# A graph transformer block on one core: earlier clears and gathers, a first layer norm in three groups, and column-tiled Gram products

## The chip, the cores and the metric

The kernel runs on one core of a Trainium2 chip. The metric is the device time of one execution in microseconds (us). PE is the matrix engine, DVE the vector engine, ACT the scalar engine, POOL the GpSimd engine and SP the engine that issues most of the plain DMAs.

## The reference

3125 nodes of 256 features, 53,125 edges sorted by their target (25,000 in both directions, and a loop at each node), and three blocks:

```python
xn = _layernorm(x)
# graph attention, 8 heads of 32: softmax over a node's incoming edges
x_proj = (xn @ W).reshape(n, 8, 32); alpha = einsum(x_proj, a_src / a_dst)
att = softmax_over_incoming_edges(alpha_src[row] + alpha_dst[col])
gnn = segment_sum(att * x_proj[row], col)
# Taylor attention of second order, all nodes with all nodes, 8 heads of 32
q, k, v = xn @ Wqkv.T + b        # q, k normalised to length one per head
kv_mod = einsum('bhni,bhnj,bhne->bhije', kn, kn, vN)     # sums over all nodes
kv = einsum('bhnd,bhne->bhde', kn, vN)
y = 0.5 * qn qn kv_mod + scale**2 * qn kv + scale**4 * vsum;  y = y / y_norm
x = x + gnn + y @ Wproj.T + bproj
# feed forward with one of 8 experts per node
h = gelu(layernorm(x) @ W1 + b1);  e = argmax(softmax(h @ Wg + bg))
x = x + prob_e * (h @ Wd[e] + bd[e])
```

`y_norm` needs, among others, the sum over all nodes of kn kn^T (the Gram matrix of the normalised keys) and the sum of kn, for each head.

## The kernel before, in words

The nodes are 25 tiles of 125 rows. Each engine runs a program written by hand; the order of the work on an engine is the order of its code, and semaphores (`wait_ge`, `then_inc`) join the engines. Five stages follow each other.

**First layer norm.** x comes in five DMAs of five tiles each (`x_in`). DVE takes statistics (`row_stats`), forms the variances of tiles 0 to 14 in one group and of 15 to 24 in a second (`layer_norm_var`), ACT takes the roots, DVE finishes (`layer_norm_rstd`) and writes `xn` (`normalise`, four buffers). PE turns each tile (`a_turn`, L1190), ACT copies it to `xnT_all`, and two tiles behind PE multiplies it by eight columns (`a_alpha`, L1196), which gives the attention logits.

**Table.** When all logits are there (`a_al`), DVE, PE (L1210, L1213) and DVE again find their maximum and ACT takes the exponentials. For each of 13 pairs of tiles PE multiplies by W (L1223), DVE scales (L813), and DVE and ACT split the result into three bf16 parts (L824, L829). SP stores each pair to `table` in DRAM; `tab_out` counts the stores.

**K stage** (tiles of keys). For tile t PE makes q, k and v (`k_front`, L1264, L1266); DVE adds the bias (`k_bias`, L892, L893), sums the squares that ACT makes (`k_sums`, L898), and in `k_features` normalises k into `kd` (L912, L914) and into a PSUM bank (L913), q into `q_row` (L917), and then forms all products of two components of k, `kkx`, in one instruction of 4352 elements per row (L922). ACT's `k_keep` copies `kd` to `kkx` and to `kc` (L611, L612). PE's `k_back` multiplies v by `kkx` (L1276, L1281) and `kc` by itself (L1285, L1286) and adds this to three PSUM banks (4, 5 and 6), which three matmuls by a zero matrix (L1249) have cleared. `laid_out` writes out the order of these pieces tile by tile.

Between them run the **gathers**: POOL fetches the table's row of each edge's source (L524, 416 gathers of 128 rows, two for each quarter of a "set" of 1024 edges, in eight slots each of two buffers, so that at most 16 are ahead of PE), PE adds them up by target with a one-hot matrix (`g_part`, L1238, L1243), DVE adds the result to `acc` and `wsum` in SBUF at a column that it first loads from memory into a register (`g_add`: load L849, sums L853 and L855). 22 of the 52 sets lie in the K stage, dealt out in quarters by `K_QUARTERS`; `k_adds` on DVE is the place of the sums. In the same memory as `acc` and `wsum` lay the table's source `tb_all`, so `clear_sums`, in the order of tile 0, waits for `tab_out`, clears `acc` on DVE (L882) and `wsum` on ACT, branches over a slow path for widely spread edges that isn't taken (`if_spread`, L366), and raises `redo_over`. POOL waits for `redo_over` ahead of its first gather, and PE ahead of `k_back` of tile 0.

**Q stage, D stage, experts.** Their code does not change. They use the K stage's sums, from L933 on.

## Time and profile before

| | before |
|---|---|
| median of 3 runs | 985.63 us (984.82 to 988.3) |
| the profiled execution | 985.34 us |
| its span, first to last instruction | 983.5 us |
| PE, DVE, ACT, POOL busy | 86%, 57%, 34%, 49% of the span |
| granted PE clock, mean | 0.938 of full speed |

The engines' busy shares are means over stages that differ: in the first 20 us nearly nothing but DMA works, in the K stage (about 92 to 340 us) DVE has the most to do, from then on PE. The time that is outside the span is 1.84 us. One row of the engines' busy tenths in 40 slices of 24.6 us each shows it:

```
PE   2994678888888779999999898999999936999995
DVE  5476788888888734354463555555555361333332
PEclk9997799999999979999999998899999956999998
```

### The profile page before, as it was taken

What the parts mean: (1) busy time and instruction counts of PE and PEld (TensorE: products, weight loads), DVE (VectorE), ACT (ScalarE), POOL (GpSimd) and SP (SyncE); (2) the same over time, 40 slices, a digit from 0 to 9 for tenths busy, and PEclk for the clock granted to TensorE, in tenths of its full rate; (3) what the DMA queues carried; (4) which work ended last, traced back from release to release, by engine and by line L of the source; (5) the groups of instructions that cost most, each with busy time, mean ns of one, the idle gap of its engine ahead of it and who ended that gap; (6) DMA issues with size and microseconds to landing.
All of it is one profiled execution on the core that took longest, in us unless ns stands there. A gap on an engine that the chain in (4) does not pass through costs nothing.

```text
span 983.5 us, 19735 instructions
## 1 busy us (share of the span) xinstructions
PE 845.5 (86%) x7379; PEld 549.7 (56%) x7380; DVE 561.4 (57%) x1082; ACT 331.5 (34%) x694; POOL 478.2 (49%) x537
## 2 busy tenths in 40 slices
PE   2994678888888779999999898999999936999995
PEld 2982345555555444434545445656565526888885
DVE  5476788888888734354463555555555361333332
ACT  1343343444445324344444341243434300111110
POOL 1000577776777747777777673644300002454442
PEclk9997799999999979999999998899999956999998
DMA  9033365655665698665655553678725502544520
GB/s 227 10 105 98 102 164 161 162 153 145 161 156 154 160 245 251 161 164 156 162 151 161 134 156 99 201 220 257 222 87 181 178 1 92 162 134 146 172 76 1
DMA packets 62414, 145.72 MB, mean 148 GB/s; under 512 B 12596, under 2 KB 34440, under 8 KB 62202
## 3 DMA queue, kind: packets, MB, share of 16 engines
q0 software_dynamic: 32768, 103.58, 38.4%
q1 hardware_dynamic: 29562, 40.99, 14.4%
q8 instruction: 56, 0.92, 0.4%
q14 instruction: 28, 0.23, 0.1%
HBM read 125.35 MB, written 25.14 MB: 153 GB/s over the span
## 4 chain that ended last, share of the span: by engine, by line
PE 63%; issue 19%; DVE 12%; DMA 3%; ACT 2%; DVEq 1%; SPq 0%; POOL 0%; POOLq 0%; ACTq 0%
PE pairsum L1515 10%; PE bank L1238 6%; PE pairsum L1341 5%; PE bank L1351 5%; PE pairsum L1439 4%; DVE kkx L922 3%; PE pairsum L1264 3%; PE bank L1387 3%; PE bank L1505 2%; PE bank L1243 2%; PE pairsum L1276 2%; PE bank L1196 2%; PE bank L1223 2%; DMA hs<-hidden,ix 2%; PE bank L1276 2%
## 5 line engine op out<-in xcount | busy, mean ns | idle before, releaser
L524 POOL DMA_INDIRECT rows<-table,src_sb x416 | 401.4, 965 | 298.3 <-issue 109.7
L1515 PE MATMUL pairsum<-Wd_sb,hsT 128*128 x512 | 118.5, 385 | 0.5
L922 DVE TENSOR_TENSOR kkx<-bank,kd 125x4352 f32<-125x4352 f32 x25 | 117.3, 4692 | 0.9
L1238 PE MATMUL bank<-onehot,rows 128*128 128x72 bf16 x1968 | 93.5, 200 | 19.4 <-DVE wsum L855 12.7
L1238 PEld LDWEIGHTS bank<-onehot,rows 128*128 128x128 bf16 x1968 | 79.4, 101 | 48.7 <-issue 42.4
L1515 PEld LDWEIGHTS pairsum<-Wd_sb,hsT 128*128 128x128 f32 x512 | 95.5, 191 | 16.3 <-issue 4.1
L1439 PE MATMUL pairsum<-W_sb,dxs 128*125 128x512 f32 x200 | 96.1, 608 | 0.0
L661 ACT ACTIVATE Fb<-pairsum 128x1000 f32<-128x1000 f32 (+1 forms) x56 | 48.2, 912 | 83.9 <-PE pairsum L1341 83.9
L707 ACT ACTIVATE hsT<-bank 128x512 f32<-128x512 f32 x32 | 19.1, 597 | 159.2 <-PE bank L1505 159.2
L661 ACT ACTIVATE Fa<-pairsum 128x1000 f32<-128x1000 f32 (+1 forms) x56 | 48.2, 912 | 61.9 <-PE pairsum L1341 61.9
L1173 DVE TENSOR_TENSOR t<-pairsum,bd_bc 128x256 f32<-128x256 f32 x32 | 13.6, 425 | 92.0 <-PE pairsum L1515 92.0
L547 POOL DMA_INDIRECT out<-so,ix x32 | 32.9, 1027 | 58.9 <-DVE so L1176 56.9
L537 POOL COPY ix<-order_i 128x1 int32 (+1 forms) x32 | 6.3, 197 | 111.8 <-issue 111.6
L1341 PE MATMUL pairsum<-qT_all,sums 32*128 32x500 f32 (+1 forms) x448 | 59.0, 597 | 1.9 <-DVE wsum L855 1.9
L1067 DVE TENSOR_TENSOR hp<-pairsum,b_bc 125x512 f32<-125x512 f32 x50 | 34.6, 692 | 45.2 <-PE pairsum L1439 45.2
L1276 PE MATMUL pairsum<-kkx,qkv 125*32 125x512 f32 x200 | 31.3, 701 | 30.3 <-DVE kkx L922 15.9
L1264 PE MATMUL pairsum<-WqkvT_sb,xnT_all 128*125 128x512 f32 x100 | 49.0, 614 | 6.4 <-issue 5.3
L679 ACT ACTIVATE h<-hp 125x512 f32<-125x512 f32 x50 | 31.1, 629 | 66.1 <-DVE hp L1067 66.0
L1439 PEld LDWEIGHTS pairsum<-W_sb,dxs 128*125 128x125 f32 x200 | 34.4, 191 | 26.5 <-issue 26.5
L540 POOL DMA_INDIRECT hs<-hidden,ix x32 | 33.0, 1030 | 27.4 <-POOL ix L537 27.4
L624 ACT ACTIVATE onehot<-iota_bf,doff 128x72 bf16<-128x72 bf16 x176 | 45.6, 341 | 0.7
L978 DVE RECIPROCAL rnn<-nn 128x500 f32<-128x500 f32 (+1 forms) x14 | 41.1, 2932 | 0.0
(263 smaller groups left out, 1446.4 us busy)
## 6 DMA issues: line engine op xcount, KB each, us to landing
hidden<-h SPq DMA_DIRECT2D x25, 448.0 KB
Wd_sb<-in_Wd SPq DMA_DIRECT2D x8, 1024.0 KB, 8.8
rows<-table,src_sb POOLq DMA_INDIRECT x416
table<-tb_all SPq DMA_DIRECT2D x12, 346.5 KB
x_all<-in_x SPq DMA_DIRECT2D x5, 560.0 KB
mixo<-in_x SPq DMA_DIRECT2D x5, 560.0 KB
hidden<-mixo SPq DMA_DIRECT2D x25, 112.0 KB
hidden<-h SPq DMA_DIRECT2D x25, 52.0 KB
```

The source lines that it names most:

```text
L524: pool.indirect_dma_start(out=rows[:, v // 4 % 2, m % SLOTS, :], out_offset=None, in_=table, in_offset=bass.IndirectOffsetOnAxis(ap=src_sb ...
L624: ins = act.activation(onehot[:, b, j, 0:WIN], iota_bf[:, 0:WIN], ACT.Abs, bias=doff[:, j:j + 1], scale=-1.0)
L661: act.activation(F[s % 2][:, 2 * half:2 * half + 2, 0:n], over(pairsum[:, :], 128, 1024 * half, [[512, 2], [1, n]]), ACT.Square).then_inc( ...
L922: dve.tensor_tensor(over(kkx[b][:, :, :], P, 0, [[KROW, H], [D, FD], [1, D]]), over(B[7][:, :], P, 0, [[D, H], [0, FD], [1, D]]), over(kd[ ...
L978: dve.reciprocal(rnn[:, g, 0:n], nn[:, g, 0:n]).then_inc(q_rn, 1)
L1238: pe.matmul(into[:, EP * c:EP * c + WIN], rows[:, b, j, low * C + 128 * c:low * C + 128 * c + 128], onehot[:, b, j, 0:WIN], start=(j == 0 ...
L1264: pe.matmul(B[2][0:P, :], xnT_all[:, k, t * P:(t + 1) * P], WqkvT_sb[:, k, 0:512], start=(k == 0), stop=(k == 1))
L1276: pe.matmul(B[4 + g][D * hq:D * hq + D, :], v[:, D * h:D * h + D], kkx[b][:, h, 0:512], start=False, stop=False, skip_group_check=True)
L1341: ins = pe.matmul(B[1 + hq][:, 0:n], sums[D * hq:D * hq + D, G, :], qT_all[D * hq:D * hq + D, g, t0 * P:t0 * P + n], start=True, stop=True)
L1351: ins = pe.matmul(psN[g][D * hq:D * hq + D, 0:n], Mpair[:, g, G, D * hq:D * hq + D], F[s % 2][:, hq, 0:n], start=False, stop=(G == QT - 1) ...
L1439: ins = pe.matmul(B[3 + hf][0:P, :], dxs[:, b, k, :], W1_sb[:, k, 512 * hf:512 * hf + 512], start=(k == 0), stop=(k == 1))
L1515: ins = pe.matmul(B[2 + b % 2][:, 0:C], hsT[:, b % 2, k // 4, 128 * (k % 4):128 * (k % 4) + 128], Wd_sb[:, k, ds(col, C)], start=(k == 0), ...
```

## The change

1. The first layer norm has three groups: tiles 0 to 4, 5 to 14 and 15 to 24. The first needs only the first x DMA. Two small memsets (`hmax`, `top`) and the product for the eight columns change places with it.
2. The three matmuls that clear banks 4, 5 and 6 stand ahead of the two small products for the maximum, which move from bank 6 to bank 2; before, they stood behind the table's products.
3. `clear_sums` is taken out of tile 0: DVE and ACT wait for `tab_out` and clear ahead of the K stage's first tile. PE takes its branch there too, and waits for `redo_over` only ahead of the first gathered quarter.
4. POOL's gathers wait for `tab_out` and no longer for `redo_over` (on the path that is taken).
5. In `k_features` DVE writes the normalised k once, to the PSUM bank; ACT's `k_keep` makes the two parts of `kd` from there, and DVE's large product waits for it (`k_kd`). `g_add` moves from behind the bias to behind `q_row`.
6. `kc` gets a column of ones per head. The Gram products are eight, one per head, with 32 columns of weights and 33 moving columns, in place of two of 128 by 128 and two of one column, and their readers behind the K stage use the smaller blocks.

```diff
-            pool.wait_ge(tab_out, 32 * PAIRS)
...
-            pool.wait_ge(redo_over, 1)
+                pool.wait_ge(redo_over, 1)
+            pool.wait_ge(tab_out, 32 * PAIRS)
...
-            root(1, 0, 15)
-            for t in range(10):
+            root(1, 0, 5)
+            for t in range(4):
                 keep(t)
-            root(2, 15, T)
...
             def k_keep(t, b, i):
                 act.wait_ge(k_kn.sem, k_kn.done(t))
+                act.wait_ge(k_kkv.sem, k_kkv.ago(t, 1))
+                kn = over(B[7][:, :], P, 0, [[D, H], [1, D]])
+                act.activation(kd[:, :, 0:D], kn, ACT.Copy)
+                act.activation(kd[:, :, D:48], over(B[7][:, :], P, 0, [[D, H], [1, 16]]), ACT.Copy).then_inc(k_kd, 1)
+                act.wait_ge(k_kd, t + 1)
                 act.wait_ge(k_acc.sem, k_acc.ago(t, 2))
                 act.activation(kkx[b][:, :, KW:KW + D], kd[:, :, 0:D], ACT.Copy)
-                act.activation(over(kc[:, b, :], P, 0, [[D, H], [1, D]]), kd[:, :, 0:D], ACT.Copy).then_inc(k_kc.sem, 1)
+                act.activation(kc[:, b, :, 0:D], kd[:, :, 0:D], ACT.Copy).then_inc(k_kc.sem, 1)
...
-
-            def clear_sums(t, b, i):
-                if t == 0:
-                    act.wait_ge(tab_out, 32 * PAIRS)
-                    act.activation(wsum[:, :], over(iota_bf[:, :], 128, 0, [[0, NACC]]), ACT.Copy, scale=0.0).then_inc(acc_clear, 1)
+            act.wait_ge(tab_out, 32 * PAIRS)
+            act.activation(wsum[:, :], over(iota_bf[:, :], 128, 0, [[0, NACC]]), ACT.Copy, scale=0.0).then_inc(acc_clear, 1)
...
-            for c in range(3):
-                row_stats(c)
+            row_stats(0)
             link(dve.memset(normeps[:, H:], 1e-24))
-            layer_norm_var(0, 15)
+            layer_norm_var(0, 5)
+            row_stats(1)
             link(dve.memset(normeps[:, 0:H], (1e-12 / SCALE) ** 2))
+            layer_norm_rstd(1, 0, 5)
+            for t in range(4):
+                normalise(t)
             dve.wait_ge(w_in, 32)
             link(dve.tensor_tensor(wa_prod[:, :, :], W_sb[:, :, 0:C], over(asrc_bc[:, :], 128, 0, [[0, 2], [1, C]]), ALU.mult))
-            layer_norm_rstd(1, 0, 15)
-            for t in range(4):
-                normalise(t)
             for k in range(2):
                 ins = dve.tensor_reduce(W_sb[:, k, C:XW], over(wa_prod[:, :, :], 128, k * C, [[D, H], [1, D]]), AX.X, ALU.add)
             ins.then_inc(head_cols, 1)
-            for t in range(4, 7):
+            row_stats(2)
+            link(dve.memset(hmax[:, :], 0.0))
+            layer_norm_var(5, 15)
+            normalise(4)
+            layer_norm_rstd(2, 5, 15)
+            for t in range(5, 8):
                 normalise(t)
             row_stats(3)
-            for t in range(7, 10):
+            for t in range(8, 11):
                 normalise(t)
             row_stats(4)
...
-            link(dve.tensor_reduce(top[:, :], B[6][0:32, 0:P], AX.X, ALU.max))
+            link(dve.tensor_reduce(top[:, :], B[2][0:32, 0:P], AX.X, ALU.max))
...
+                link(dve.memset(kc[:, b, :, D:D + 1], 1.0))
...
-            def clear_sums(t, b, i):
-                if t == 0:
-                    dve.wait_ge(tab_out, 32 * PAIRS)
-                    dve.memset(acc[:, :, :], 0.0).then_inc(acc_clear, 1)
-                    dve.wait_ge(acc_clear, 2)
-                    with if_spread(dve):
-                        pipeline(dve, ET, 4, (redo_onehot, 2), (redo_add, 0))
-                        dve.wait_ge(r_acc.sem, r_acc.done(ET - 1))
-                    dve.sem_inc(redo_over, 1)
+            dve.wait_ge(tab_out, 32 * PAIRS)
+            dve.memset(acc[:, :, :], 0.0).then_inc(acc_clear, 1)
+            dve.wait_ge(acc_clear, 2)
+            with if_spread(dve):
+                pipeline(dve, ET, 4, (redo_onehot, 2), (redo_add, 0))
+                dve.wait_ge(r_acc.sem, r_acc.done(ET - 1))
+            dve.sem_inc(redo_over, 1)
...
                 dve.wait_ge(k_rn.sem, k_rn.done(t))
                 dve.wait_ge(k_kkv.sem, k_kkv.ago(t, 1))
-                dve.wait_ge(k_kc.sem, k_kc.ago(t, 1))
-                k_rnb = over(rn[:, :], P, H, [[1, H], [0, D]])
-                dve.tensor_tensor(kd[:, :, 0:D], over(qkv[:, b, :], P, C, [[D, H], [1, D]]), k_rnb, ALU.mult)
-                dve.tensor_tensor(over(B[7][:, :], P, 0, [[D, H], [1, D]]), over(qkv[:, b, :], P, C, [[D, H], [1, D]]), k_rnb, ALU.mult)
-                dve.tensor_tensor(kd[:, :, D:48], over(qkv[:, b, :], P, C, [[D, H], [1, 16]]),
-                                  over(rn[:, :], P, H, [[1, H], [0, 16]]), ALU.mult)
+                dve.tensor_tensor(over(B[7][:, :], P, 0, [[D, H], [1, D]]), over(qkv[:, b, :], P, C, [[D, H], [1, D]]),
+                                  over(rn[:, :], P, H, [[1, H], [0, D]]), ALU.mult).then_inc(k_kn.sem, 1)
                 dve.wait_ge(k_qt.sem, k_qt.ago(t, 2))
                 dve.tensor_tensor(over(q_row[:, b, :], P, 0, [[D, H], [1, D]]),
                                   over(qkv[:, b, :], P, 0, [[D, H], [1, D]]), over(rn[:, :], P, 0, [[1, H], [0, D]]),
-                                  ALU.mult).then_inc(k_kn.sem, 1)
-                dve.wait_ge(k_kn.sem, k_kn.done(t))
+                                  ALU.mult).then_inc(k_qn, 1)
+                k_adds(t - 1)
+                dve.wait_ge(k_kd, t + 1)
                 dve.wait_ge(k_acc.sem, k_acc.ago(t, 2))
                 dve.tensor_tensor(over(kkx[b][:, :, :], P, 0, [[KROW, H], [D, FD], [1, D]]),
                                   over(B[7][:, :], P, 0, [[D, H], [0, FD], [1, D]]),
                                   over(kd[:, :, :], P, 0, [[48, H], [1, FD], [1, D]]), ALU.mult).then_inc(k_kkv.sem, 1)
-            def k_adds(n, b, i):
-                for u in ended(K_QUARTERS[n - 1]) if n else ():
+            def k_adds(r):
+                for u in ended(K_QUARTERS[r - 1]) if r >= 1 else ():
                     g_add(u, u % 2, u // 2)
-            laid_out(T, 2, (k_bias, 1), (k_adds, 0), (k_sums, 1), (k_features, 1), (clear_sums, 1))
+            laid_out(T, 2, (k_bias, 1), (k_sums, 1), (k_features, 1))
+            k_adds(T - 1)
 
...
+                dve.tensor_scalar(ksum[:, g:g + 1], accC[:, 132 + 33 * g + D:132 + 33 * g + D + 1], SCALE ** 2 / N, None, ALU.mult)
+                link(dve.scalar_tensor_tensor(over(Mgram[:, g, :], 128, 0, [[D, 4], [1, D]]), over(accC[:, :], 128, 132 + 33 * g, [[0, 4], [1, D]]),
+                                              0.5 / N, over(headmask[:, :], 128, 0, [[D, 4], [1, D]]), ALU.mult, ALU.mult))
...
+            pe.wait_ge(consts, 1)
+            for bnk in (4, 5, 6):
+                pe.matmul(B[bnk][:, :], Mdiag[:, 0, :], over(Mdiag[:, :, :], 128, 0, [[0, 4], [1, 128]]), start=True, stop=True)
             pe.wait_ge(a_top, 1)
-            pe.transpose(B[6][0:32, 0:P], hmax[:, :], ident[0:P, 0:P]).then_inc(a_topT, 1)
-            pe.wait_ge(consts, 1)
+            pe.transpose(B[2][0:32, 0:P], hmax[:, :], ident[0:P, 0:P]).then_inc(a_topT, 1)
             pe.wait_ge(a_diag, 1)
-            pe.matmul(B[6][0:P, 128:128 + H], rones[0:32, 0:P], topdiag[:, 0:H], start=True, stop=True).then_inc(a_max, 1)
+            pe.matmul(B[2][0:P, 128:128 + H], rones[0:32, 0:P], topdiag[:, 0:H], start=True, stop=True).then_inc(a_max, 1)
...
-            pe.wait_ge(consts, 1)
-            for bnk in (4, 5, 6):
-                pe.matmul(B[bnk][:, :], Mdiag[:, 0, :], over(Mdiag[:, :, :], 128, 0, [[0, 4], [1, 128]]), start=True, stop=True)
...
                 for g in range(2):
-                    kn = kc[:, b, 128 * g:128 * g + 128]
-                    pe.matmul(B[6][:, 132 + 129 * g:132 + 129 * g + 128], kn, kn, start=False, stop=False, skip_group_check=True)
-                    ins = pe.matmul(B[6][:, 132 + 129 * g + 128:132 + 129 * g + 129], kn, kkx[b][:, 0, 576:577],
-                                    start=False, stop=False, skip_group_check=True)
+                    for hq in range(4):
+                        h = 4 * g + hq
+                        ins = pe.matmul(B[6][D * hq:D * hq + D, 132 + 33 * g:132 + 33 * g + 33], kc[:, b, h, 0:D], kc[:, b, h, :],
+                                        start=False, stop=False, skip_group_check=True)
                 ins.then_inc(k_acc.sem, 1)
...
-            def redo_first(t, b, i):
-                if t == 0:
-                    pe.wait_ge(span_int, 1)
-                    with if_spread(pe):
-                        pipeline(pe, ET, 2 * SLOTS, (redo_tile, 0))
-                    pe.wait_ge(redo_over, 1)
+            pe.wait_ge(span_int, 1)
+            with if_spread(pe):
+                pipeline(pe, ET, 2 * SLOTS, (redo_tile, 0))
...
                 for u, part in K_QUARTERS[n]:
+                    if u == 0 and part == 0:
+                        pe.wait_ge(redo_over, 1)
                     g_part(u, u % 2, u // 2, part)
-            laid_out(T, 2, (k_back, 0), (q_turn, 0), (k_front, 2), (redo_first, 1), (k_sets, 0))
+            laid_out(T, 2, (k_back, 0), (q_turn, 0), (k_front, 2), (k_sets, 0))
```

Where it moves instructions, at three places. First DVE at one tile of the K stage with sums to add; `bank` is the PSUM bank of the normalised k, `base_row` the column, `acc` and `wsum` the gathered sums. Before:

```order
L849 TENSOR_LOAD base_row
L849 ISA x2
L853 ISA [waits g_acc,g_quarter]
L853 TENSOR_TENSOR acc<-acc,pairsum 128x2x72
...
L855 TENSOR_TENSOR wsum<-wsum,pairsum 128x72
L898 TENSOR_REDUCE ss<-sq 125x16 [waits k_mx,k_sq]
...
L907 TENSOR_TENSOR rn<-rcp,normfac 125x16 [waits k_rc]
L912 TENSOR_TENSOR kd<-qkv,rn 125x8x32 [waits k_kc,k_kkv,k_rn]
L913 TENSOR_TENSOR bank<-qkv,rn 125x256
L914 TENSOR_TENSOR kd<-qkv,rn 125x8x16
L917 TENSOR_TENSOR q_row<-qkv,rn 125x256 [waits k_qt]
L922 TENSOR_TENSOR kkx<-bank,kd 125x8x544 [waits k_acc,k_kn]
```

Now:

```order
L920 TENSOR_TENSOR rn<-rcp,normfac 125x16 [waits k_rc]
L923 TENSOR_TENSOR bank<-qkv,rn 125x256 [waits k_kkv,k_rn]
L926 TENSOR_TENSOR q_row<-qkv,rn 125x256 [waits k_qt]
L863 TENSOR_LOAD base_row
L863 ISA x2
L867 ISA [waits g_acc,g_quarter]
L867 TENSOR_TENSOR acc<-acc,bank 128x2x72
L869 REGISTER_ALU
L869 TENSOR_TENSOR wsum<-wsum,bank 128x72
L932 TENSOR_TENSOR kkx<-bank,kd 125x8x544 [waits k_acc,k_kd]
```

Two of the four small products have gone, and the register load and the two sums stand between `q_row` and the large product, which waits for `k_kd` (ACT's copies).

DVE around the clear of `acc`. Before, in the order of tile 0:

```order
L917 TENSOR_TENSOR q_row<-qkv,rn 125x256 [waits k_qt]
L922 TENSOR_TENSOR kkx<-bank,kd 125x8x544 [waits k_acc,k_kn]
L882 MEMSET acc 128x6506 [waits tab_out]
L366 TENSOR_LOAD span_i [waits acc_clear]
L366 ISA x2
L366 COMPARE_AND_BRANCH
```

Now, behind the small memsets of the K stage and ahead of the first bias; the second piece is what stands behind the branch:

```order
L878 MEMSET kc 125x8 [waits dve_chain]
L877 MEMSET kkx 125x8x2 [waits dve_chain]
L878 MEMSET kc 125x8 [waits dve_chain]
L895 MEMSET acc 128x6506 [waits dve_chain,tab_out]
L367 TENSOR_LOAD span_i [waits acc_clear]
L367 ISA x2
L367 COMPARE_AND_BRANCH
...
L897 UNCONDITIONAL_BRANCH [waits r_acc]
L905 TENSOR_TENSOR qkv<-pairsum,bqkv_bc 125x512 [waits k_acc,k_mm]
L906 TENSOR_TENSOR qkv<-pairsum,bqkv_bc 125x256
L911 TENSOR_REDUCE ss<-sq 125x16 [waits k_mx,k_sq]
```

The clear, the load of `span_i` and the branch are the same instructions, one tile earlier.

PE behind the last logits (L1196 before, L1207 now). Before:

```order
L1196 MATMUL bank<-W_sb,xnT_all 125x8
L1210 MATMUL bank<-ident,hmax 32x125 [waits a_top]
L1213 MATMUL bank<-topdiag,rones 125x8 [waits a_diag,consts]
L1223 MATMUL bank<-W_sb,xnT_all 125x256 x4
L1223 MATMUL pairsum<-W_sb,xnT_all 125x256 x4
...
L1223 MATMUL bank<-W_sb,xnT_all 125x256 [waits a_y]
L1223 MATMUL bank<-W_sb,xnT_all 125x256
L1249 MATMUL pairsum<-Mdiag 128x512 [waits consts]
L1249 MATMUL bank<-Mdiag 128x512 x2
L1264 MATMUL pairsum<-WqkvT_sb,xnT_all 125x512 [waits k_qkv,kkx_ones,c_in]
```

Now:

```order
L1207 MATMUL bank<-W_sb,xnT_all 125x8
L1222 MATMUL pairsum<-Mdiag 128x512 [waits consts]
L1222 MATMUL bank<-Mdiag 128x512 x2
L1224 MATMUL pairsum<-ident,hmax 32x125 [waits a_top]
L1226 MATMUL pairsum<-topdiag,rones 125x8 [waits a_diag]
L1236 MATMUL bank<-W_sb,xnT_all 125x256 x4
L1236 MATMUL pairsum<-W_sb,xnT_all 125x256 x4
```

The three clearing matmuls (`Mdiag`, 512 columns) have moved ahead of the two products for the maximum.

## Rows read from the trace of the kernel before

**Rows 1.** The chain of waits, 0 to 150 us: start, duration (us), what.

```profile
23.35 0.51 PE pairsum L1190 x2
...
50.23 3.71 PE bank L1223 x8
...
56.65 3.45 PE bank L1223 x16
```

**Rows 2.** The timeline, DVE, 10 to 24 us: start, duration, engine, line, operation, idle before.

```profile
10.61 1.73 DVE L748 BATCH_NORM_STATS2 st_all<-x_all 125x6 f32<-125x256 f32 x5 [2.51 <-DMA x_all<-in_x]
...
13.42 1.73 DVE L748 BATCH_NORM_STATS2 st_all<-x_all 125x6 f32<-125x256 f32 x5 [1.08 <-DMA x_all<-in_x]
...
17.23 0.25 DVE L741 RECIPROCAL delta<-rstd 125x15 f32<-125x15 f32 x1
...
17.94 1.38 DVE L752 TENSOR_SCALAR xn<-x_all,rstd,nmr 125x256 f32<-125x256 f32 x4
...
19.24 0.74 DVE L766 TENSOR_REDUCE W_sb<-wa_prod 128x8 f32<-128x256 f32 x2
```

**Rows 3.** The timeline, 44 to 62 us, PE and DVE.

```profile
48.56 0.39 PE L1210 MATMUL bank<-ident,hmax 125*32 125x125 f32 x1 [0.46 <-DVE hmax L799]
...
54.05 0.69 DVE L813 TENSOR_TENSOR yw<-bank,w 125x512 f32<-125x512 f32 x1 [3.21 <-PE bank L1223]
...
56.68 0.69 DVE L813 TENSOR_TENSOR yw<-pairsum,w 125x512 f32<-125x512 f32 x1 [1.95 <-PE pairsum L1223]
```

**Rows 4.** The instructions of line 366: duration min/median/max (ns), first and last start.

```profile
L366 POOLq TENSOR_LOAD <-span_i x1: 499/499/499, 84.5 to 84.5; - x1
```

**Rows 5.** The timeline, 74 to 112 us.

```profile
87.41 0.69 DVE L892 TENSOR_TENSOR qkv<-pairsum,bqkv_bc 125x512 f32<-125x512 f32 x1 [4.95 <-PE pairsum L1266]
...
92.65 4.69 DVE L922 TENSOR_TENSOR kkx<-bank,kd 125x4352 f32<-125x4352 f32 x1
...
98.64 5.48 DVE L882 MEMSET acc<- 128x6506 f32 x1 [1.30 <-issue]
...
105.85 0.69 DVE L892 TENSOR_TENSOR qkv<-pairsum,bqkv_bc 125x512 f32<-125x512 f32 x1 [1.73 <-issue]
...
105.97 1.15 POOL L524 DMA_INDIRECT rows<-table,src_sb  x1 [99.27 <-DVEq L887]
...
110.62 4.69 DVE L922 TENSOR_TENSOR kkx<-bank,kd 125x4352 f32<-125x4352 f32 x1
```

**Rows 6.** The timeline, DVE, one tile of the K stage.

```profile
199.17 4.69 DVE L922 TENSOR_TENSOR kkx<-bank,kd 125x4352 f32<-125x4352 f32 x1
...
203.78 0.68 DVE L892 TENSOR_TENSOR qkv<-pairsum,bqkv_bc 125x512 f32<-125x512 f32 x1
...
205.86 0.69 DVE L898 TENSOR_REDUCE ss<-sq 125x16 f32<-125x512 f32 x1 [0.72 <-ACT sq L603]
...
207.33 0.18 DVE L907 TENSOR_TENSOR rn<-rcp,normfac 125x16 f32<-125x16 f32 x1
...
207.88 0.43 DVE L913 TENSOR_TENSOR bank<-qkv,rn 125x256 f32<-125x256 f32 x1
...
208.87 4.69 DVE L922 TENSOR_TENSOR kkx<-bank,kd 125x4352 f32<-125x4352 f32 x1
```

**Rows 7.** The timeline, ACT, the same tile.

```profile
204.93 0.38 ACT L596 ACTIVATE qT_all<-pairsum 128x250 f32<-128x250 f32 x1 [2.12 <-DVE qkv L893]
...
206.79 0.22 ACT L606 ACTIVATE nrm<-ss 125x16 f32<-125x16 f32 x1 [0.96 <-DVE ss L901]
```

**Rows 8.** The instructions of line 922, all tiles.

```profile
L922 DVE TENSOR_TENSOR kkx<-bank,kd x25: 4691/4692/4694, 92.6 to 335.5; 125x4352 f32<-125x4352 f32 x25
```

**Rows 9.** The instructions of line 849, the column of the sums.

```profile
L849 DVEq TENSOR_LOAD <-base_row x52: 302/306/503, 121.4 to 734.9; - x52
```

**Rows 10.** The timeline, PE, the first of the Gram products of one tile.

```profile
206.00 0.49 PE L1285 MATMUL bank<-kc 125*128 125x128 f32 x2
```

**Rows 11.** Busy time and granted clock by stretch: start:end, length, busy (instructions), clock, DMA.

```profile
340.00:342.00 2.00, 2.00 (x17) 0.52 (x18) 0.57 (x3) 0.00 (x0) 1.39 (x3) 0.50 0.56 165
```

33 lines of the change are left out of this document (18 added, 15 removed).

## The prediction, made before the changed kernel was run

> **What bounds the kernel now.** I read the chain of waits first, since it says stage by stage which engine the end hangs on, then the timeline where the chain changes engines, then one steady tile, and last the single lines.
>
> In the first 20 us nothing but DMA and statistics runs: DVE waits for x, and the third x DMA ends its wait at 13.42 [rows 2]. From 20 us to 48 us PE is the bound: it turns a tile and multiplies it by eight columns, tile 5's turn begins at 23.35, and each tile takes 1.15 us (a turn of 0.51, then 0.64) [rows 1]. At 48.56 the product for the maximum starts, and the table follows; its first scaling waits 3.21 us for PE and its second 1.95 [rows 3]. From there DVE has no gap to the end of the table. In the K stage the period is DVE's: 25 large products between 92.6 and 335.5 [rows 8], 9.70 from one to the next in the tile of rows 6 (199.17 to 208.87) and 9.78 in the mean of the last 23 periods, from 110.62 on. That tile shows what a period is made of: bias, a wait for ACT's squares (0.72), two hand-overs with ACT for the norms, four small products of which the first starts right behind `rn`, and 4.69 us of `kkx` [rows 6]. The sums of the gathered rows stand in the wait for ACT and cost nothing today. Between tile 0 and tile 1 the period is not 9.70 but 17.97 (92.65 to 110.62): there lie the clear of 5.48, the 1.30 ahead of it and the 1.73 behind it [rows 5]. POOL sees the table's last store at 84.5 at the latest, when its branch loads a register [rows 4], yet its first gather runs at 105.97, after 99.27 us without work [rows 5].
>
> **The start.** DVE can do the second statistics at 10.61 to 12.34, then the root's three small operations (17.23 to 17.94, so 0.71) and four normalisations (1.30 from start to the next operation), and stands at 14.4. What lies between the third statistics' end (15.15) and 17.94 is one group's variance, the product for the eight columns and one 0.71: 2.79 in all. The change has the same three there, now for the second group, plus the two reductions (0.65), the third statistics (1.7) and one normalisation (0.35): 19.9 for the normalisation of tile 5, and about 0.6 to its turn, 20.5 [rows 2]. Before it is 23.35 [rows 1]. PE keeps its 1.15 per tile from there, so the logits end 2.85 us sooner; I take 2.6, because the third group's variance then stands about 0.2 in PE's way.
>
> **The clearing matmuls.** They were free: behind the table PE had nothing to do until DVE's last memsets. Now they stand between the logits and the maximum. The clock row reads full speed there, but durations tell more: the eight records of 256 columns of the table's first pair take 3.71 us, and 16 of the same shape 3.45 from 56.65 on [rows 1]. So a record takes 0.43 at 1.2 GHz and 0.215 at 2.4 GHz, and the rise came 5.7 us after the first of them. Six records of 512 columns cost 2.6 us at full and 5.1 at half speed. The logits are done 0.4 ahead of the 48.56 of the product for the maximum [rows 3], so 2.6 sooner the clears start at 45.5. They end at 50.6 at half speed throughout; with a rise at some 49.7 it is 50.2. The product for the maximum then starts at 50.2, which is 1.65 later than before, and the first pair's products at 51.7. But these then run at full speed: the first pair is done at 53.4, the second at 55.2, and DVE's second scaling starts there and not at 56.68 [rows 3]. From that one on DVE has no gap, so the table ends **1.5 us sooner** (bounds: 2.1 of loss, if the clears bring no rise, which is rival B; 2.6 of gain, if it comes in the middle of the clears).
>
> **The clear and tile 0.** The last store is seen at 84.5 less 1.5, at 83.0 [rows 4]. Clear 5.48 and branch 1.73 [rows 5] put the first bias at 90.3, where it was at 87.41. From bias to `kkx` it is 5.24 as before (ACT's table load is in it), less 0.1 for the new hand-over: 95.4. Tile 1's bias follows 4.69 later at 100.1, its `kkx` 4.77 later still (105.85 to 110.62), less 0.1: 104.8 against 110.62, **5.8 us sooner**. That is the 8.5 us of clear taken out from between the tiles, less the 2.9 that tile 0 starts later, and small change. The cover is gone for the stores' latency: each us by which the last store lands later is a us of the end. PE's two first fronts and its own branch fit in the time of the clear.
>
> **The steady tile.** `rn` ends at 207.51. Today the bank's product starts at 207.88 and `kkx` at 208.87 [rows 6]. Now the bank's product comes right behind `rn`, 207.54 to 207.97. ACT needs about 0.04 to start (as in rows 6 and 7, where the norm follows the sums), and copies 256 and 128 elements per row: 0.38 for 250 elements from a bank, the next one starting 0.28 behind it, and 0.22 for 16 [rows 7], so 0.3 for the second; 0.62 together, and 0.03 back: 208.67. Meanwhile DVE writes `q_row` (207.88 to 208.30), loads the column (0.31 [rows 9], with its two register steps about 0.7 from issue) and adds, both sums taking 0.36 to the next operation: 208.80. The load can start while `q_row` runs, as it runs under `kkx` today. So 0.2 are gained in a tile without sums and 0.07 in one with: 20 of the 23 periods from tile 1 on have sums, 3 have none, which gives **2.0 us**. Bounds: if the load begins only behind `q_row`, `kkx` starts at 209.37 and each tile with sums loses 0.5, 10 us in all; if the sums were fully hidden, 0.2 x 23 are 4.6 us of gain. I take 2.0, near the hidden end, because the load's own row shows it at 121.4 while the engine is in the `kkx` of 121.3.
>
> **The Gram products.** Two records of 128 columns take 0.49 [rows 10]; there are two such pairs in each tile and two pairs of single columns, about 0.9 in all. Sixteen passes of 33 columns, a quarter of that width, I put at 0.35 (an estimate). PE gets 0.55 us of room in each of 25 tiles, 14 us of its time, at no gain, since it waits for `kkx` at the end of each. The one place where it counts is the last tile: the K stage's sums are read behind it. There PE ran at 1.2 GHz, since it had idled before (340 to 342 us, granted 0.50) [rows 11]. The products save up to 1.1 there. But PE, no longer waiting for gathers, is through with the tile before sooner and idles longer, so it stays slow for longer; that gives the same back. I set 0, bounds 1 of loss and 2.5 of gain.
>
> **The earlier gathers.** They start at about 83.2 instead of 105.97. All 16 that the buffers hold are in by 104, and PE's first quarter of a set comes at about 115. In the first tiles PE then doesn't wait for rows; DVE didn't wait for these waits before, so nothing is gained. From the Q stage on both kernels are where PE's reading sets the pace.
>
> **Sum.** 5.8 + 2.0 + 0 = 7.8 us. 985.34 less 7.8 is 977.5 for a profiled execution, and the median stands 0.29 above it: **977.8 us**.
>
> One page speaks against the change. The Trainium skill, SBUF — State Buffer, section "SBUF: two separate sides", says that DVE and GpSimd share a pair of ports, which whoever comes first holds for the whole instruction while the other stands still. No row here has a clear beside a gather. By that rule the clear could start up to one gather's preparation later and the sum would be about 1 us less, 978.8; a gather held up by the clear would cost nothing, because the lead of 16 is complete before it is wanted.
>
> **The rivals.**
> *A, the freed PE gives more.* For it: the clock row of the last tile, and that three of the 23 periods are about 0.3 longer than the rest. If PE enters the last tile at 2.4 GHz, that stretch is 2.5 us shorter, and a smooth stage gives 0.5 more: 974.8. Against it: the last tile's wait is DVE's time, which nothing shortens.
> *B, the clock doesn't rise during the clears.* Then the clears end at 50.6, the product for the maximum starts 2.1 later than before, and the first two pairs run as slowly as before: the table ends 2.1 later and not 1.5 sooner, and 3.6 us of the gain are gone: 981.4. For it: through 28 us of small matmuls it hadn't risen. Against it: the clears are as dense as the products under which it rose.
> *C, slower: the register load is exposed.* One mechanism, at DVE's `q_row` in 20 tiles: 0.5 us each is 10 us, and without the 1.4 gained there: 985.6 - 5.8 - 0.6 + 10 = 989.2. It decides from 0.32 us per tile on. For it: behind the clear the same kind of load and branch takes 1.73. Against it: row 9's 0.31 and the load under `kkx`.
> *D, only the clear pays.* The hand-over through ACT takes as long as the two products it replaces, and the clear starts about 1 later beside a gather. 985.6 - 5.8 + 1 = 980.8.
>
> **How the numbers follow.** Forecast 48% (its own range 974.5 to 981), A 17%, B 11%, C 9%, D 15%. The measurement tells about 0.5%, so the lines are 980.7 and 990.6. Faster: the forecast's cases nearly whole, A, and a third of B and D, and a third of B and D, 0.70. Slower by over 0.5%: the worse part of C, 0.06. Within: 0.24. by over 0.5%: the worse part of C, 0.05. Within: 0.24. The range of 8 in 10 is 972.5 to 985.5: it takes in A, B and D and leaves out C and the far ends of the unknown costs.
>
> **What would show it.** In the profile of the changed kernel: tile 5's turn at 20.5; the product for the maximum at 50.2 and the table's second scaling at 55.2; the clear at about 83.1 and the second `kkx` at 104.8; periods of 9.63 with sums and 9.50 without, and the load of the column starting before `q_row` ends; the first gather at 83 to 84. I am wrong if the period is above 9.70 (C), if the second scaling comes behind 56.7 (B), or if the stretch from the last `kkx` to the sums' first reader (6.3 us or so) shrinks by over 1 us (A).

## The result and the profile after

The changed kernel took 976.68 us in the median of 4 runs (976.32 to 977.38) against 985.6 for the kernel before beside it: a ratio of 0.9914 with a 95% interval of 0.9896 to 0.9933, so 0.7 to 1.0% faster. 977.8 had been forecast. Its profiled execution took 976.32, with a span of 974.4 and a mean granted clock of 0.932. The time is nearly as forecast, but the terms of the sum aren't, as this table shows. Each row is a point that both traces have; the gain is how much sooner it comes than before.

| point | before | after | gain | forecast gain |
|---|---|---|---|---|
| logits read (`hmax`) | 48.14 | 46.71 | 1.43 | 2.6 |
| the table's second scaling | 56.68 | 56.29 | 0.39 | 1.5 |
| first bias of the K stage | 87.41 | 92.79 | -5.38 | -2.9 |
| second `kkx` | 110.62 | 106.62 | 4.00 | 5.8 |
| last `kkx` | 335.53 | 327.00 | 8.53 | 7.8 |
| the K sums' first reader (`sumsT`) | 347.26 | 338.05 | 9.21 | 7.8 |
| end of the span | 983.5 | 974.4 | 9.1 | 7.8 |

The start and the table, from the timeline of PE and DVE of the changed kernel (start, duration, engine, line, operation, idle before and what ended it):

```profile
12.13 1.73 DVE L757 BATCH_NORM_STATS2 st_all<-x_all 125x6 f32<-125x256 f32 x5 [2.48 <-DMA x_all<-in_x]
...
46.71 0.37 DVE L813 TENSOR_REDUCE hmax<-bank 125x8 f32<-125x200 f32 x1 [3.83 <-PE bank L1207]
...
46.52 2.06 PE L1222 MATMUL pairsum<-Mdiag 128*128 128x512 f32 x2
48.37 3.12 PE L1222 MATMUL bank<-Mdiag 128*128 128x512 f32 x4
51.33 0.27 PE L1224 MATMUL pairsum<-ident,hmax 125*32 125x125 f32 x1
...
52.54 1.99 PE L1236 MATMUL bank<-W_sb,xnT_all 128*125 128x256 f32 x8
...
56.29 0.69 DVE L827 TENSOR_TENSOR yw<-pairsum,w 125x512 f32<-125x512 f32 x1 [0.96 <-PE pairsum L1236]
```

The second x transfer ends DVE's wait at 12.13, where it was 10.61 in the profiled execution before [rows 2]; from there DVE has no gap. The six clearing records take 4.8 us and push the maximum's product to 51.33 (48.56 in [rows 3]). In return the first pair's eight records take 1.99, against 3.71 in the kernel before.

The clear: the row of the chain of waits (start, duration, what) that ends with the last store, and then the timeline of the same kernel, 80 to 94 us:

```profile
81.44 2.73 DMA table<-tb_all
```

```profile
84.45 1.15 POOL L526 DMA_INDIRECT rows<-table,src_sb  x1 [77.74 <-DMA table<-tb_all]
84.58 2.91 ACT L643 ACTIVATE wsum<-iota_bf 128x3253 f32<-128x3253 bf16 x1 [5.07 <-DMA table<-tb_all]
85.58 5.48 DVE L895 MEMSET acc<- 128x6506 f32 x1 [3.25 <-issue]
...
92.79 0.69 DVE L905 TENSOR_TENSOR qkv<-pairsum,bqkv_bc 125x512 f32<-125x512 f32 x1 [1.73 <-issue]
```

The store lands at 84.17. GpSimd's gather starts 0.28 after it and ACT's clear 0.41; DVE's clear starts 1.41 after it. The first gather, at 105.97 before [rows 5], is at 84.45.

One tile of the K stage with sums, from the timeline of DVE, and ACT's two new copies in it:

```profile
324.16 0.69 DVE L911 TENSOR_REDUCE ss<-sq 125x16 f32<-125x512 f32 x1 [1.07 <-ACT sq L608]
...
325.62 0.17 DVE L920 TENSOR_TENSOR rn<-rcp,normfac 125x16 f32<-125x16 f32 x1
325.83 0.43 DVE L923 TENSOR_TENSOR bank<-qkv,rn 125x256 f32<-125x256 f32 x1
326.17 0.42 DVE L926 TENSOR_TENSOR q_row<-qkv,rn 125x256 f32<-125x256 f32 x1
326.64 0.30 DVE L867 TENSOR_TENSOR acc<-acc,pairsum 128x144 f32 x1
326.87 0.22 DVE L869 TENSOR_TENSOR wsum<-wsum,pairsum 128x72 f32 x1
327.00 4.68 DVE L932 TENSOR_TENSOR kkx<-bank,kd 125x4352 f32<-125x4352 f32 x1
...
326.30 0.38 ACT L617 ACTIVATE kd<-bank 125x256 f32<-125x256 f32 x1 [0.99 <-DVE bank L923]
326.58 0.27 ACT L618 ACTIVATE kd<-bank 125x128 f32<-125x128 f32 x1
```

From `rn` to `kkx` it is 1.38, where it was 1.54 [rows 6]. DVE comes from the sums straight into `kkx`, and the column's load shows no gap. Most such periods are 9.52 to 9.54, and one without sums is 9.41; the mean of the last 23 fell from 9.78 to 9.58. The wait for the squares is 1.07 and was 0.72: the sums no longer stand in it.

### The profile page after: what moved, and what is told of

It is laid out like the page before. It is cut to its first block, busy times and chain, and to the rows that moved or that the text cites. A ratio compares the mean times of both kernels' runs of the same rounds, so it can differ in the third digit from the quotient of the medians.

```text
span 974.4 us, 20174 instructions
## 1 busy us (share of the span) xinstructions
PE 835.2 (86%) x7579; PEld 534.9 (55%) x7580; DVE 549.1 (56%) x1044; ACT 345.7 (35%) x745; POOL 476.8 (49%) x537
## 3 DMA queue, kind: packets, MB, share of 16 engines
q1 hardware_dynamic: 29562, 40.99, 14.5%
## 4 chain that ended last, share of the span: by engine, by line
PE 45%; issue 26%; DVE 18%; DMA 5%; ACT 3%; DVEq 1%; POOL 0%; SPq 0%; POOLq 0%; ACTq 0%
PE pairsum L1524 6%; PE bank L1251 5%; PE pairsum L1350 5%; PE bank L1360 5%; PE pairsum L1448 4%; DMA hs<-hidden,ix 4%; DVE kkx L932 3%; PE bank L1396 3%; PE bank L1207 2%; PE bank L1256 2%; DVE qkv L905 1%; PE bank L1370 1%; DVE ss L911 1%; PE bank L1514 1%; ACT sq L608 1%
## 5 line engine op out<-in xcount | busy, mean ns | idle before, releaser
L1274 PE MATMUL pairsum<-WqkvT_sb,xnT_all 128*125 128x512 f32 x100 | 51.7, 642 | 14.4 <-issue 9.5
L1078 DVE TENSOR_TENSOR hp<-pairsum,b_bc 125x512 f32<-125x512 f32 x50 | 34.6, 691 | 45.8 <-PE pairsum L1448 45.8
L1286 PE MATMUL pairsum<-kkx,qkv 125*32 125x512 f32 x200 | 33.3, 743 | 22.8 <-DVE kkx L932 22.8
L1448 PEld LDWEIGHTS pairsum<-W_sb,dxs 128*125 128x125 f32 x200 | 34.6, 192 | 26.8 <-issue 26.8
```

The source lines that it names most:

```text
L1078: dve.tensor_tensor(hp[:, b, 512 * hf:512 * hf + 512], B[3 + hf][0:P, :], b1_bc[:, 512 * hf:512 * hf + 512], ALU.add).then_inc(d_hb.sem, 1)
L1274: pe.matmul(B[2][0:P, :], xnT_all[:, k, t * P:(t + 1) * P], WqkvT_sb[:, k, 0:512], start=(k == 0), stop=(k == 1))
L1448: ins = pe.matmul(B[3 + hf][0:P, :], dxs[:, b, k, :], W1_sb[:, k, 512 * hf:512 * hf + 512], start=(k == 0), stop=(k == 1))
```

## The experiments

Each kernel is the changed one with the edit shown, unless it says otherwise. Each group of experiments has its own runs of the kernel before (medians 984.7 to 984.9), and single executions of one kernel differ by 1 to 8 us, so times are read beside the traces' stage points. In all the profiled executions the end follows `sumsT` by 634 to 638 us: what is won up to there reaches the end.

**The old hand-over.** DVE writes `kd` and the bank itself, and the sums stand behind the bias:

```diff
-                act.activation(kd[:, :, 0:D], kn, ACT.Copy)
-                act.activation(kd[:, :, D:48], over(B[7][:, :], P, 0, [[D, H], [1, 16]]), ACT.Copy).then_inc(k_kd, 1)
...
+                dve.tensor_tensor(kd[:, :, 0:D], over(qkv[:, b, :], P, C, [[D, H], [1, D]]), k_rnb, ALU.mult)
+                dve.tensor_tensor(over(B[7][:, :], P, 0, [[D, H], [1, D]]), over(qkv[:, b, :], P, C, [[D, H], [1, D]]), k_rnb, ALU.mult)
+                dve.tensor_tensor(kd[:, :, D:48], over(qkv[:, b, :], P, C, [[D, H], [1, 16]]),
+                                  over(rn[:, :], P, H, [[1, H], [0, 16]]), ALU.mult)
...
-                k_adds(t - 1)
...
-            laid_out(T, 2, (k_bias, 1), (k_sums, 1), (k_features, 1))
+            laid_out(T, 2, (k_bias, 1), (k_adds, 0), (k_sums, 1), (k_features, 1))
```

> Changed kernel, with the norms handed over as before (DVE writes kd, the bank and kd's 16 columns itself, ACT only copies from kd) and the sums added behind the bias. Everything else of the change stays, the narrow Gram products and the early gathers too. Theory H, the steady tile's gain is the hand-over: the period from one kkx to the next goes back from 9.58 to 9.78 in the mean, 23 x 0.20 = 4.6 us, so a profiled 980.9 and a median of 981.2. Rival R, the gain of the tile comes from PE (the Gram products no longer in its way, gathers in before they are wanted): the period stays at 9.58 and the time at 976.7.

Measured: 980.89 us, ratio 0.9957 (0.9942 to 0.9972). The first `kkx` is at 97.04 and the last at 330.47, the second at 106.37, so the mean of 23 periods is 9.74, nearly all 9.70. H holds in the main: the hand-over with its sums is 4 us and not 4.6. The kernel before's own mean of 9.78 has in it three periods that are 0.25 to 0.3 longer, which don't come back here; what took them away is open.

**The sums back in the wait.** The hand-over through ACT stays; the two additions move.

```diff
-                k_adds(t - 1)
...
-            laid_out(T, 2, (k_bias, 1), (k_sums, 1), (k_features, 1))
+            laid_out(T, 2, (k_bias, 1), (k_adds, 0), (k_sums, 1), (k_features, 1))
```

> Changed kernel, with the two additions of the gathered sums put back behind the bias, where DVE waits for ACT's squares; the hand-over through ACT stays. Theory S, the additions cost DVE 0.12 in each of the 20 tiles that have them and the wait for the squares (1.07 there now, 0.72 with the additions behind the bias) covers them: every period is the 9.41 of a tile without sums, so 20 x 0.12 = 2.4 us less, 974.3. Rival T, the load of the column now stands between bias and the squares' sum with nothing to hide it (0.3 to 0.7 per tile, against 0.6 of additions and load in the wait): the periods with sums become 9.6 or more and the time 977 to 980. Rival U: the end of kkx is set by ACT's copies in both orders, no change, 976.7.

Measured: 972.78 us, ratio 0.9891 (0.9865 to 0.9918). From the timeline of DVE:

```profile
247.70 4.69 DVE L931 TENSOR_TENSOR kkx<-bank,kd 125x4352 f32<-125x4352 f32 x1 [0.29 <-ACT kd L618]
...
257.11 4.69 DVE L931 TENSOR_TENSOR kkx<-bank,kd 125x4352 f32<-125x4352 f32 x1 [0.29 <-ACT kd L618]
```

Nearly every period is 9.41 to 9.42, and DVE waits 0.29 for ACT's copies in each: theory S. The part of the change that put the sums between `q_row` and `kkx` thus cost 0.12 in each of 20 tiles, though the hand-over around it gained. The last tile gave 1.2 more, 9.88 from the last `kkx` to `sumsT`; I come back to that.

**The gathers held back**, until the clear is done:

```diff
             pool.wait_ge(tab_out, 32 * PAIRS)
+            pool.wait_ge(redo_over, 1)
             for v in range(4 * SETS):
```

> Changed kernel, with the gathers held back until DVE's clear of the sums is done, as before the change (but the clear still stands ahead of tile 0). Theory P, shared ports: the clear now starts 1.41 after the last store (85.58 against 84.17) because the first gather's 1.15 stands beside it; without the gather it starts at 84.6, all of the K stage is 1.0 sooner and the time 975.7. Rival F, the gap ahead of a large clear is fixed (it was 1.30 in the kernel before too, with GpSimd idle): it starts at 85.6 here as well. Then only the gathers move, to 91.5; 16 of them take 20 us, PE wants the first at 114, and the time stays at 976.7.

Measured: 974.92 us, ratio 0.99 (0.9874 to 0.9926), which is the changed kernel's within the intervals. From its timeline, with GpSimd idle:

```profile
83.67 2.91 ACT L644 ACTIVATE wsum<-iota_bf 128x3253 f32<-128x3253 bf16 x1 [5.11 <-DMA table<-tb_all]
84.67 5.48 DVE L896 MEMSET acc<- 128x6506 f32 x1 [3.30 <-issue]
```

DVE's clear starts 1.00 behind ACT's here, and 1.00 with a gather beside it (85.58 and 84.58 above). Behind the last store it starts 1.41 in both (83.26 here, 84.17 above). Rival F: the gap isn't the gather's. The gathers' early start, for itself, is worth nothing in the changed kernel.

**The clears ahead of the logits.** The three products of `Mdiag` move from behind the last logits to ahead of the first turn, where PE idles until 15.1.

```diff
+            pe.wait_ge(consts, 1)
+            for bnk in (4, 5, 6):
+                pe.matmul(B[bnk][:, :], Mdiag[:, 0, :], over(Mdiag[:, :, :], 128, 0, [[0, 4], [1, 128]]), start=True, stop=True)
             for t in range(T + 2):
                 if t < T:
                     a_turn(t)
```

> Changed kernel, with the three clearing products ahead of the logits' turns, where PE has nothing to do until 15.1. Theory W, the clears at the old spot cost as much as they give: the product for the maximum starts at 46.9 instead of 51.33, but the table's first products run at 1.2 GHz again, so the second scaling comes 8.1 behind it as in the kernel before (48.56 to 56.68), at 55.0 instead of 56.29: 1.3 us less, 975.4. Rival X, the clock rises early because of them and stays up through the logits: tile turns of 1.15 become about 0.6 to 0.8 and the end is DVE's normalisations, several us less, 971 to 974. Rival Y: the first pairs lose more than the maximum gains, 977 to 978.

Measured: 972.79 us, ratio 0.9888 (0.9864 to 0.9912). Timeline of PE and DVE, and then busy time and granted clock by stretch (start:end, length, PE, PEld, DVE, ACT and POOL busy with counts, clock, DMA share, GB/s):

```profile
6.85 2.04 PE L1213 MATMUL pairsum<-Mdiag 128*128 128x512 f32 x2 [6.85 <-POOL Mlin L500]
8.68 2.72 PE L1213 MATMUL bank<-Mdiag 128*128 128x512 f32 x4
...
45.26 0.37 DVE L813 TENSOR_REDUCE hmax<-bank 125x8 f32<-125x200 f32 x1 [3.83 <-PE bank L1207]
...
53.02 0.69 DVE L827 TENSOR_TENSOR yw<-pairsum,w 125x512 f32<-125x512 f32 x1 [1.16 <-PE pairsum L1237]
```

```profile
8.00:12.00 4.00, 3.41 (x6) 1.03 (x4) 2.91 (x13) 0.21 (x1) 0.00 (x0) 1.00 1.13 245
12.00:16.00 4.00, 1.51 (x7) 0.97 (x7) 3.83 (x14) 1.14 (x3) 0.00 (x0) 0.72 1.13 225
20.00:24.00 4.00, 4.00 (x22) 4.00 (x22) 4.00 (x14) 1.39 (x4) 0.00 (x0) 0.50 0.74 279
```

From `hmax` to the second scaling it is 7.76 here, 9.58 in the changed kernel's profile and 8.54 in the one before. In six other kernels with the clears at the changed kernel's place (the three just told and three below) it was 8.9 to 10.2, as the clock rises sooner or later in them, and in three others with the same clears first 8.1 to 8.6. The means are 9.48 and 8.15: the clears at the changed spot cost 1.3, what W said for this stretch. The time itself is 2.6 below W's and lies in X's range: in this execution the second x transfer came 1.45 sooner as well (10.68), and 1.6 more are gained behind `sumsT`, where nothing was changed. But X's mechanism fell: with a change of the clock ahead of it the row now tells the level in the logits, 0.50 (1.2 GHz), though PE is busy in the whole of each stretch.

**Both edits together**: sums in the wait, clears first.

> Changed kernel with both earlier edits together: the additions behind the bias, and the clearing products ahead of the logits. Theory A, they act in different stages and add up: 3.9 by the additions (2.7 in the periods, 1.2 in the last tile) and 1.8 by the clears, 976.7 - 5.7 = 971.0, and the profiled gap from the second x transfer's arrival to the table's second scaling is 42.3 us as with the clears alone. Rival B: the last tile's 1.2 was luck of the clock and goes, 972.2; or the gains overlap and it stays near 972.8.

Measured: 970.85 us, ratio 0.9856 (0.9838 to 0.9873), theory A. The stage point was met less well: from the x transfer (11.39) to the second scaling (54.17) it is 42.8, not 42.3.

**GpSimd clears the accumulators**, on top of both. DVE and ACT go on without them, and PE's first front no longer waits for the columns of ones:

```diff
+            pool.memset(acc[:, :, :], 0.0).then_inc(acc_clear, 1)
+            pool.memset(wsum[:, :], 0.0).then_inc(acc_clear, 1)
...
             def g_add(u, b, i):
+                if isinstance(u, int) and u == 0:
+                    dve.wait_ge(acc_clear, 2)
...
-            dve.memset(acc[:, :, :], 0.0).then_inc(acc_clear, 1)
```

> The kernel of the run beside it, and in addition GpSimd clears both accumulators (6506 and 3253 columns) ahead of its first gather instead of DVE and ACT, DVE waits for that only at the first addition of gathered sums, and PE's first product of the K stage doesn't wait for the columns of ones. So the first bias no longer stands behind the last store and the clear: it starts at 80 to 82.5 (DVE's last small clear) instead of about 89, which is 8 us or more. Theory F, GpSimd's clear runs beside DVE at no cost: the second kkx is 8 to 10 us sooner and the time 962 to 963. Rival P, the two engines share their ports for a whole instruction: some DVE work of tile 0 or 1 stands still for GpSimd's 5 to 8 us, which shows as a gap or as one record of kkx far above 4.69, and only 1 to 4 us are gained, 967 to 970. Rival G, slower: the gathers start some 8 to 10 us later, at 92, and PE waits for the rows in the first tiles, 971 to 974.

Measured: 963.19 us, ratio 0.9779 (0.9763 to 0.9795). Timeline of DVE and POOL:

```profile
82.46 0.69 DVE L905 TENSOR_TENSOR qkv<-pairsum,bqkv_bc 125x512 f32<-125x512 f32 x1 [1.84 <-issue]
...
84.65 0.69 DVE L911 TENSOR_REDUCE ss<-sq 125x16 f32<-125x512 f32 x1 [1.16 <-ACT sq L611]
...
87.02 0.42 DVE L926 TENSOR_TENSOR q_row<-qkv,rn 125x256 f32<-125x256 f32 x1
87.72 4.69 DVE L931 TENSOR_TENSOR kkx<-bank,kd 125x4352 f32<-125x4352 f32 x1 [0.29 <-ACT kd L621]
...
82.67 5.52 POOL L504 MEMSET acc<- 128x6506 f32 x1 [75.97 <-DMA table<-tb_all]
88.14 2.81 POOL L505 MEMSET wsum<- 128x3253 f32 x1
91.12 1.15 POOL L529 DMA_INDIRECT rows<-table,src_sb  x1 [0.17 <-issue]
```

While GpSimd clears, from 82.67 to 90.95, each of DVE's operations has its usual duration (0.69, 0.42, 4.69). The first bias comes 8.35 sooner than in the run beside it (82.46, 90.81) and the second `kkx` 7.9 (96.76, 104.64), and 7.7 are in the time. Theory F.

**Six clears in place of three** on that kernel.

> The kernel in which GpSimd clears the accumulators (963.2), with the three clearing products ahead of the logits run twice over, six instead of three, so that PE is busy from 6.9 to about 14 where it idled from 11.4 to 13.6. With three, the granted clock rose near 10 and was at 0.50 from 16 to 48. Theory K, the clock falls again during the logits whatever was before, since their products keep it at 1.2 GHz for 28 us: no change, 963.2 (or up to 0.5 more where the six end behind the first turn). Rival L: once up it stays up, a tile takes 0.6 to 0.8 instead of 1.15, and the logits end 5 to 9 us sooner: 954 to 958.

Measured: 962.5 us, ratio 0.9774 (0.9754 to 0.9794), against 963.19 for its base (0.9763 to 0.9795): the same. Its windows:

```profile
12.00:16.00 4.00, 2.80 (x11) 1.02 (x9) 3.83 (x14) 1.02 (x3) 0.00 (x0) 1.00 1.13 241
20.00:24.00 4.00, 4.00 (x23) 4.00 (x23) 3.96 (x14) 1.48 (x4) 0.00 (x0) 0.50 0.76 280
```

The clock is up when the turns begin and has fallen again by 20 us. `hmax` stands 34.58 behind the second x transfer (45.59 less 11.01), as in the changed kernel (46.71 less 12.13). Theory K.

**The clear back between tile 0 and tile 1**, on all engines.

> Changed kernel with the clear of the accumulators put back between tile 0 and tile 1 on DVE, ACT and PE; the early gathers and all else stay. Theory C, the clear ahead of tile 0 gives what the prediction's sum took, 8.5 out of the stretch between the first two kkx against a later first bias: after the change the second kkx stands 50.3 behind the table's second scaling (106.62 - 56.29), before it 53.9 (110.62 - 56.68), so 3.6 us are lost and the time is 980.3. Rival: with the gathers started at 84 and the narrower hand-over tile 0 is cheaper now and only 1 to 2 us are lost, 978.

Measured: 980.99 us, ratio 0.9967 (0.995 to 0.9984). The second `kkx` (111.90) stands 55.4 behind the second scaling (56.46), so 5.1 are lost and not 3.6. One row of DVE tells where the other 1.5 are:

```profile
94.26 4.69 DVE L937 TENSOR_TENSOR kkx<-bank,kd 125x4352 f32<-125x4352 f32 x1 [1.98 <-ACT kd L618]
```

ACT's 2.9 us clear of `wsum` stands ahead of its copies into `kd` of tile 0, and `kkx` now waits for these, 1.98 and not 0.29. Less that 1.7, moving the clear gives 3.4. The prediction's sum had 4.1 for it: its 5.8, less the 1.5 of the table and the 0.2 of two hand-overs. The gap ahead of the clear, which moves along with it, takes 1.2 of this, and ACT's squares of tile 0, which start 0.5 sooner behind the bias than here, give 0.5 back.

**Two groups again in the first layer norm.**

> Changed kernel with the first layer norm in two groups again, as before. The end of the logits is read against the arrival of the second x transfer, as that varies by 1.5 us from run to run: in the kernel before it is 37.5 behind it (48.12 - 10.61), after the change 34.5. Theory D: this kernel is at 37.5 again (or at 34.7 behind the third transfer's arrival), 2.5 to 3 us slower than the changed kernel in the time too, 979.5. Rival: the rise of the clock within the clears comes at another moment and takes 1 of it away or adds it, 978.5 to 980.5; rival Z: the start is hidden behind PE anyway, 976.7.

Measured: 980.42 us, ratio 0.9947 (0.9931 to 0.9964). The second and the third x transfer end DVE's waits at 11.25 and 13.87, and `hmax` is read at 48.58, 34.7 behind the third, as in the kernel before (48.14 less 13.42). Theory D; the third group is worth the distance between two transfers, 2.6 to 2.8.

**The old Gram products.**

> Changed kernel with the Gram and k sums as two products of 128 columns and two single columns per tile again. Theory N, PE has room in every tile, so the narrow form is worth nothing until the last tile: the period stays at 9.58 and only the stretch from the last kkx to its sums' first reader is longer by what the products take there, 0.3 at full clock to 1.1 at half speed, 977.0 to 977.8. Rival R, PE's room matters in the tiles in which it waits for gathers or squares, and shows as more periods of 9.7 to 10.0 as in the kernel before: 0.5 to 1.5 more, 978 to 979.

Measured: 976.88 us, ratio 0.9929 (0.9897 to 0.996), the same as the changed kernel's. The periods' mean is 9.56, so PE's room is worth nothing in the tiles. From the last `kkx` to `sumsT` it is 12.06, and 11.05 in the changed kernel; but over all the kernels with the narrow form whose gathers were ahead this stretch was 9.9 to 12.3, by how much of it PE spends at 1.2 GHz. In the changed kernel that is (the same view of windows):

```profile
330.00:332.00 2.00, 1.23 (x18) 0.96 (x22) 2.00 (x3) 0.78 (x2) 1.39 (x3) 0.69 0.52 157
332.00:334.00 2.00, 2.00 (x12) 0.39 (x8) 0.04 (x1) 0.00 (x0) 1.49 (x2) 0.50 0.74 186
334.00:336.00 2.00, 2.00 (x56) 1.32 (x48) 0.00 (x0) 0.32 (x1) 1.60 (x2) 0.96 0.62 152
```

The timelines of PE tell the clock's part from that of the Gram products. These are the first Gram product and the next turn of a query in the last tile, in the kernel before and then in the changed one:

```profile
343.44 0.49 PE L1285 MATMUL bank<-kc 125*128 125x128 f32 x2
...
344.36 0.41 PE L1258 MATMUL pairsum<-ident,q_row 125*128 125x125 f32 x2
```

```profile
334.89 0.30 PE L1296 MATMUL bank<-kc 125*32 125x33 f32 x16
335.12 0.43 PE L1268 MATMUL pairsum<-ident,q_row 125*128 125x125 f32 x2
```

The Gram products take 0.92 before, 0.91 in this run and 0.23 in the changed kernel, all at the upper clock (0.38 in three runs in which it was still low there). What stands ahead of them from the last `kkx` on is 7.91 and 7.89, and what stands behind them 2.90 and 2.93. So the 0.7 gained at the end of the stage is theirs, and the spread of 9.9 to 12.3 comes mainly from the products ahead of them, the first of which start at 1.2 GHz or not (2.0 to 3.9 us).

**The squares first**, on the kernel in which GpSimd clears. ACT squares as soon as the first bias operation is through, and copies the turned queries afterwards; the branch on the span stands behind the first bias:

```diff
-                act.wait_ge(k_qkv.sem, k_qkv.done(t))
-                if t >= 2:
-                    q_turned(t - 2, b, i - 1)
+                act.wait_ge(k_b1, t + 1)
                 act.wait_ge(k_ss.sem, k_ss.ago(t, 1))
                 act.activation(sq[:, :], qkv[:, b, 0:2 * C], ACT.Square).then_inc(k_sq.sem, 1)
+                if t >= 2:
+                    act.wait_ge(k_qkv.sem, k_qkv.done(t))
+                    q_turned(t - 2, b, i - 1)
```

> The kernel in which GpSimd clears the accumulators (963.2), with two edits: ACT squares behind the first bias operation alone (its 512 columns are all that the squares read) and copies the turned queries after the squares and not ahead of them; and the branch on the span stands behind the first bias and not ahead of it. Theory V: in a tile the squares' sum starts 1.50 behind the first bias operation instead of 2.08 (0.68 of bias, 0.15 to ACT, 0.63 of squares, 0.04 back), so a period is 8.83 instead of 9.41, 24 x 0.58 = 14 us, and the branch's 1.7 goes into ACT's time of tile 0, 0.5 to 1.5: 948 to 949. Rival M, another engine becomes the bound: PE is busy 7.9 of a period and GpSimd's gathers take 1.25 each, 10.0 for a set of eight, at 0.87 sets per tile 8.7, so periods of 9.0 to 9.2, and 953 to 957. Rival Q, later stages give it back, because gathers had been ahead of need and now aren't: 958 to 962.

Measured: 955.71 us, ratio 0.9706 (0.9667 to 0.9746); 7.5 gained where 14 were expected. DVE's tile, and then PE and DVE at the end of the stage:

```profile
196.63 0.22 DVE L872 TENSOR_TENSOR wsum<-wsum,pairsum 128x72 f32 x1
196.87 0.69 DVE L914 TENSOR_REDUCE ss<-sq 125x16 f32<-125x512 f32 x1
...
298.23 4.69 DVE L934 TENSOR_TENSOR kkx<-bank,kd 125x4352 f32<-125x4352 f32 x1 [0.29 <-ACT kd L622]
...
315.63 0.81 PE L1253 MATMUL pairsum<-onehot,rows 128*128 128x72 bf16 x12 [4.42 <-DMA rows<-table,src_sb]
...
317.76 0.69 DVE L945 COPY sumsT<-bank 128x512 f32<-128x512 f32 x1 [13.70 <-PE bank L1329]
```

The wait for the squares is gone and most periods are 8.71 to 8.76, less than V said. But one is 11.14, PE waits for gathered rows in the last tiles, and from the last `kkx` to `sumsT` it is 19.5 instead of 11.6: the periods give 13, and the stage's end takes 8 of it back. Rival M, at another place than it said: the gathers' 10.0 us a set don't lengthen the periods but pile up at the stage's end.

**The clear shared out**, on the kernel with the squares first. GpSimd clears only half of `acc`, ACT the other half and `wsum` behind its part of tile 0, and six clearing products stand ahead of the logits. The branch on the span stands behind tile 0's large product:

```diff
-            pool.memset(acc[:, :, :], 0.0).then_inc(acc_clear, 1)
-            pool.memset(wsum[:, :], 0.0).then_inc(acc_clear, 1)
+            pool.memset(acc[:, 1, :], 0.0).then_inc(acc_clear, 1)
...
+            def clear(t, b, i):
+                if t == 0:
+                    act.wait_ge(tab_out, 32 * PAIRS)
+                    for into in (wsum[:, :], acc[:, 0, :]):
+                        act.activation(into, over(iota_bf[:, :], 128, 0, [[0, NACC]]), ACT.Copy, scale=0.0).then_inc(acc_clear, 1)
```

> The kernel with the squares first (955.7), with two edits: the six clearing products ahead of the logits, and the clear of the accumulators shared out: GpSimd clears half of acc (3253 columns, 2.8), ACT the other half and wsum (2.9 each) behind its part of tile 0, where it waits 4.6 for tile 1. The branch on the span stands behind tile 0 then and costs DVE 1.7 between tile 0 and tile 1. Theory G, the end of the K stage now hangs on the gathers: the last kkx starts at 298.2 but its sums are read at 317.8, 19.5 later, against 11.0 to 11.6 where the gathers are ahead. The gathers start 5.5 sooner (85.2 for 90.7), so the K stage ends up to 5.5 sooner although DVE's own chain is 1.7 later, and the clears give the 0.7 that the run with six showed: 949 to 951. Rival H, the gathers gain nothing, as the last sets' products and the turned sums behind them are PE's own time: 956 to 957. Rival I: ACT's 5.8 ends at 91.2 and its squares of tile 1 are late, or the first one-hots: 951 to 954.

Measured: 949.41 us, ratio 0.963 (0.9604 to 0.9656), theory G.

```profile
86.16 1.15 POOL L528 DMA_INDIRECT rows<-table,src_sb  x1 [0.17 <-issue]
...
298.31 4.69 DVE L939 TENSOR_TENSOR kkx<-bank,kd 125x4352 f32<-125x4352 f32 x1 [0.29 <-ACT kd L621]
...
310.11 0.90 PE L1258 MATMUL pairsum<-onehot,rows 128*128 128x72 bf16 x12 [1.55 <-DMA rows<-table,src_sb]
...
312.33 0.69 DVE L950 COPY sumsT<-bank 128x512 f32<-128x512 f32 x1 [8.98 <-PE bank L1334]
```

The gathers start 4.2 sooner (86.16, 90.35). The last `kkx` is where it was, but its sums are read 5.4 sooner. This kernel is 3.7% faster than the one before the change and 2.9% faster than the changed one (0.963 over 0.9914, from different groups of runs). DVE waits 8.98 there, against 6.01 in the changed kernel, and PE waits 1.55 for rows within that: the stage's end still hangs on the gathers in part.

## Why the prediction was right in its total, and where it wasn't

**The start: the mechanism right, the size hung on an arrival.** `hmax` follows the second x transfer by 34.6 us in the changed kernel and the third by 34.7 in the one before. The forecast of 20.5 for tile 5's turn took the second transfer at 10.61, from one execution; in the changed kernel's it ended DVE's wait at 12.13, and the turn came at 21.92. Over the fourteen profiled executions of this study, the one before included, it was at 10.6 to 12.1. With 10.61 the gain would have been 2.95, so the 2.6 was 1.2 too much for this execution and 0.35 too little for one with the early arrival.

**The clearing matmuls: right in kind.** Forecast were 1.1 lost between the logits and the second scaling, and 1.04 were (8.54 to 9.58). They ran at half speed for most of their 4.8 us, and the first pairs then at full speed. What the step left unasked was whether they had to stand there: first in the program they cost nothing.

**The clear: the step that failed.** The prediction let the clear start right behind the last store, at 83.1, and had the first bias 35.1 behind the second scaling; it is 36.5. The missing 1.4 is the gap ahead of the clear. Rows 5 show one of 1.30 in the kernel before, and I had counted it among what moving the clear takes away, but it moves with it. It isn't a gather beside it, since it's there without one. The rows suggest that it is the clear's own time, of which the clear's record leaves out the beginning. In the eight traces whose clear waits for the last store, its record starts 1.41 or 1.42 behind it. Where the clear waits for nothing, the gap is 1.30 (1.31 with the clear back in tile 0), and gap and record together are 6.78. DVE's `kkx` of 4352 columns takes 4.69 and its products of 512 columns 0.69, which is 1.04 ns for each column more; 6506 columns at that rate would be 6.78. This is an estimate from these rows: no run clears another size on DVE, so the cause isn't shown.

On the ports the Trainium skill, SBUF — State Buffer, section "SBUF: two separate sides", was given too wide a reading in the prediction. There the Trainium skill ties the lock to DVE operations in the two-port mode, or with two SBUF inputs against a GpSimd operation that reads SBUF. No trace here shows a stall: DVE's clear takes 5.48 with gathers beside it and without, the gathers beside it keep their 0.95, and GpSimd's clears hold up none of DVE's operations.

**Tile 0.** From first bias to second `kkx` 13.83 us against a forecast of 14.5; this part was 0.7 better. 0.4 of it are the two hand-overs, 1.26 from `rn` to `kkx` where it had been 1.55 and 1.59, and 0.2 are ACT's squares, which start 1.05 behind the first bias and not 1.22.

**The steady tile: the mis-sized term, 4.5 instead of 2.0.** In a tile without sums 0.29 is gained and not 0.2, since `kkx` starts 1.27 behind `rn` where 1.34 was worked out. In a tile with sums it is 0.17 and not 0.07: the column's load shows no gap behind `q_row`, and the additions make such a period 0.12 longer than the others, nearly the 0.13 forecast, on a hand-over that is itself shorter than forecast. 20 x 0.10 and 3 x 0.09 are 2.3 of the 2.5 missing. Rival C, the exposed load, didn't happen.

**The end of the K stage: 0.7 instead of 0.** The Gram products gave 0.69 in the last tile. The prediction took them to run at 1.2 GHz there, and the clock to give back what they save. They ran at full clock in both kernels, and the stretch ahead of them was the same, so nothing was given back; other executions differ there by up to 1.9. The prediction also puts the stretch from the last `kkx` to the first reader at 6.3: from the end of `kkx` it is 7.0 in the kernel before and 6.4 in the changed one. Rival A had 2.5 for a last tile at full clock; with the sums moved back into the wait one execution nearly showed that (9.88, 1.2 less than the changed kernel).

**The gathers.** As forecast, their start gives nothing: it is 21.5 us sooner, and without it the time is the same. Only once the periods fell to 8.71 did it decide.

Taken together: 1.1 too much up to the table (1.2 for the start, less 0.1) and 1.4 for the missing gap stand against 0.7, 2.5 and 0.7 too little for the rest, which leaves 1.4 more than the 7.8 forecast. That the total was so near is luck: errors of 2.5 one way and 3.9 the other partly cancelled. Of the chances, "slower" stands there twice, with 0.06 and 0.05; only 0.06 adds up to one with the others.

## What to carry to other kernels

- An operation that is moved takes the gap ahead of it along. Count what the trace shows in front of it as part of it, until something shows otherwise. Compare its recorded time with what the same engine needs for a column elsewhere in the trace.
- Where an engine waits for another in every period, put its own side work into that wait, and look at what the other does first: here the copy of the turned queries stood ahead of the squares and the squares behind an operation that they don't read, 0.7 us in each of 24 tiles.
- Work that nobody needs for 20 us belongs on the engine that idles; when the periods have become shorter, look at the end of the stage for the engine that had been ahead before.

## What the runs showed of the hardware

- With the clears ahead of the logits, PE's clock went up while products of 512 columns ran and was down again by 20 us among turns and products of 8 columns, though PE was busy the whole time from then on: 0.50 granted from 20 to 44 us, with three clears and with six. A clock won ahead of them was lost in them.
- In the changed kernel's profile the granted clock reads 1.00 from the first microsecond, while the durations are those of 1.2 GHz until about 50 us (3.12 for four clearing records of 512 columns, against 1.88 for the same four in the kernel before, behind the table); with a change of the clock earlier in the trace the row agrees with the durations.
- GpSimd cleared 6506 columns of f32 in 5.52 us, beside DVE and at no cost to it. DVE's record of the same clear is 5.48, but 6.78 with the gap ahead of it, so GpSimd was at least as fast.
- The record of DVE's large clear started 1.41 or 1.42 behind the last store in all eight traces in which it waits for it, and 1.30 or 1.31 behind the operation ahead of it where it had nothing to wait for. The estimate above takes the 1.30 for the clear's own time.
- Eight f32 Gram products of 33 columns, each with 32 columns of weights, took 0.23 us to the next operation, and the two of 128 columns and two of one column that they replace 0.92, both at full clock.
